# Three weight loads of a fused perceiver block issued from SyncE's queue in place of ScalarE's

**Profiler page.** How to read it: one execution, slowest core, us unless ns; L and a number is a source line. 1 busy time by engine, 2 the same in 40 slices (tenths; PEclk the granted TensorE clock), 3 DMA queues, 4 the chain that set the end, 5 groups by cost and what they waited for, 6 DMA issues and landing times.

```text
span 310.3 us, 5999 instructions
## 1 busy us (share of the span) xinstructions
PE 291.1 (94%) x1938; PEld 221.4 (71%) x1938; DVE 236.9 (76%) x718; ACT 220.5 (71%) x415; POOL 180.8 (58%) x192
## 2 busy tenths in 40 slices
PE   7899999999979989999999979899999977999996
PEld 7587767777757757657656747577779756979894
DVE  4356986778899978977696796799677549787676
ACT  1716799987949976997888858899786224675642
POOL 3642677877859997697998869566865103000000
PEclk9999999999999999999999999999999999899999
DMA  7999869989968999999999979967999990000000
GB/s 224 407 417 329 154 129 144 186 154 152 171 130 151 222 176 201 162 184 188 192 211 190 190 135 202 189 103 142 167 161 178 311 372 17 1 3 2 0 17 18
DMA packets 143552, 51.84 MB, mean 167 GB/s; under 512 B 136473, under 2 KB 139297, under 8 KB 142753
## 3 DMA queue, kind: packets, MB, share of 16 engines
q1 hardware_dynamic: 142416, 49.36, 77.7%
q10 hardware_dynamic: 1104, 2.10, 2.3%
HBM read 17.63 MB, written 0.26 MB: 58 GB/s over the span
## 4 chain that ended last, share of the span: by engine, by line
PE 56%; DVE 13%; POOL 9%; ACT 7%; issue 7%; DMA 6%; SPq 1%; DVEq 0%; POOLq 0%; ACTq 0%
POOL p L1028 7%; PE ps L874 6%; PE ps L1175 6%; PE ps L1147 6%; PE ps L1177 5%; PE ps L1176 5%; PE ps L1149 5%; PE ps L1148 5%; DMA pT<-p 4%; PE ps L893 3%; DVE scores L1470 3%; PE ps L1100 3%; DMA ctxT_s<-in_ctx_turned_dram 2%; ACT scores L1251 2%; ACT p L1258 2%
## 5 line engine op out<-in xcount | busy, mean ns | idle before, releaser
L1028 POOL TENSOR_TENSOR p<-scores,p 128x512 f16<-128x512 f32 x128 | 149.6, 1192 | 51.2 <-ACT p L1258 50.7
L1470 DVE CUSTOM_DVE_ANT_0 scores<-ps,mask_bias,row_max 128x512 f32<-128x512 f32 x96 | 71.8, 748 | 29.5 <-PE ps L1149 28.1
L1175 PE MATMUL ps<-pT,ctx_hi 128*128 128x256 f16 x256 | 70.2, 274 | 2.3 <-DMA pT<-p 2.3
L1177 PE MATMUL ps<-pT,ctx_lo 128*128 128x256 f16 x256 | 69.8, 273 | 0.0
L1176 PE MATMUL ps<-pT,ctx_hi 128*128 128x256 f16 x256 | 69.8, 273 | 0.0
L1258 ACT ACTIVATE p<-scores 128x1024 f16<-128x1024 f32 x64 | 67.6, 1056 | 1.9
L1147 PE MATMUL ps<-ctxT_hi,qs_hi 128*128 128x512 f32 (+1 forms) x128 | 56.7, 443 | 5.7 <-DVE row_max L1470 4.2
L1149 PE MATMUL ps<-ctxT_hi,qs_lo 128*128 128x512 f32 (+1 forms) x128 | 49.5, 387 | 0.0
L1148 PE MATMUL ps<-ctxT_lo,qs_hi 128*128 128x512 f32 (+1 forms) x128 | 49.4, 386 | 0.0
L1251 ACT ACTIVATE scores<-scores,neg_max,q_scale 128x1024 f32<-128x1024 f32 x32 | 39.5, 1234 | 13.1 <-DVE neg_max L1477 12.9
L1175 PEld LDWEIGHTS ps<-pT,ctx_hi 128*128 128x128 f16 x256 | 25.1, 98 | 23.9 <-issue 13.3
(11 more groups left out here) (188 smaller groups left out, 519.6 us busy)
## 6 DMA issues: line engine op xcount, KB each, us to landing
wq_s<-in_L_xattn_Wq_dram SPq DMA_DIRECT2D x4, 512.0 KB, 9.8
ctxT_s<-in_ctx_turned_dram SPq DMA_DIRECT2D x2, 1024.0 KB, 10.1
ctx_s<-in_ctx_dram SPq DMA_DIRECT2D x2, 1024.0 KB, 13.0
wo_s<-in_L_xattn_Wo_dram SPq DMA_DIRECT2D x2, 1024.0 KB, 15.8
pT<-p SPq DMA_TRANSPOSE x128, 3.4
gu_b<-_L_ffn_gate_up_proj_dram SPq DMA_DIRECT2D x4, 512.0 KB, 6.9
down_b__126<-in_L_ffn_down_proj_dram SPq DMA_DIRECT2D x6, 256.0 KB, 8.1
gu_a<-_L_ffn_gate_up_proj_dram ACTq DMA_DIRECT2D x2, 512.0 KB, 5.1
```

Of the source, the lines that this page charges most:

```text
L1028: last = pool.tensor_tensor(p16[:, q, 1, keys], scores[:, q // 2, q % 2 * QUARTER:(q % 2 + 1) * QUARTER][:, keys], p16[:, q, 0, keys], ALU ...
L1175: pe.matmul(u_bank, ch, hi, start=(kb == 0), stop=False)
L1177: mm = pe.matmul(u_bank, cl, hi, start=False, stop=(kb == KB - 1))
L1470: dve.tensor_tensor_reduce(scores[:, h, keys], bank(i % 2), mask_bias[:, b, keys], 1.0, row_max[:, par, i - 1:i] if i % 4 else -MASKED[b], ...
```

**Old kernel.**

| What | Before |
|---|---|
| median time | 312.3 us |
| profiled execution: its time, its span | 312.0 us, 310.3 us |
| TensorE matmul busy | 291.1 us (94%) |
| VectorE busy | 236.9 us (76%) |
| ScalarE busy | 220.5 us (71%) |
| GpSimd busy | 180.8 us (58%) |
| TensorE idle until a transposed tile landed | 2.3 us, 3 times |
| DMA transposes: count, issue to landing | 128, 3.4 us (median) |
| chain that ended last | PE 56%, DVE 13%, POOL 9%, ACT 7%, issue 7%, DMA 6% |

**Task.**

```python
# cross attention: 16 heads of 128, 8 key/value heads, keys of 2048 context rows
h = layernorm(x)
q = h @ Wq;  k = ctx @ Wk;  v = ctx @ Wv
attn = softmax(where(mask, q @ k.T / sqrt(128), -inf))
x = x + (attn @ v) @ Wo
# causal self attention, 16 heads of 16, unit norm, rope on every second head
h = layernorm(x)
q, k, v = split(h @ w_qkv)
x = x + softmax(causal(rope(unit(q)) @ rope(unit(k)).T * q_gain)) @ v @ w_out
# experts: top 2 of 8, softmax over the two router logits
h = layernorm(x)
gate, up = split(h @ gate_up_proj[e] + gate_up_proj_bias[e])
out_e = ((clip(up) + 1) * gate * sigmoid(1.702 * gate)) @ down_proj[e] + down_proj_bias[e]
x = x + sum(score[e] * out_e)
```

**Modification.** The three loads leave ScalarE's body. SyncE issues them in its loop over the pairs: `w_qkv_s` ahead of the transposes of pair 7, and the experts 0 and 1 of `gu_a` ahead of those of the pairs 11 and 13. Each keeps the wait that guards its destination. With one queue for both, the loads and the transposes are issued in one order.

```diff
@@ SyncE
             for a in range(PAIRS):
+                if a == G - 1:
+                    sp.wait_ge(wprime_pe, G)
+                    sp.dma_start(w_qkv_s[:, :, :], w_qkv.rearrange("(c p) n -> p c n", p=P)).then_inc(attn_w_in, 16)
+                if a in (G + 3, G + 5):
+
+                    sp.wait_ge(q_split_ready, G)
+                    gu_load((a - G - 3) // 2)
                 for q in range(4):
                     for piece in range(2):
                         turn(a, q, piece)
@@ ScalarE
             def body(m):
                 if m == 1:
                     act.wait_ge(small_in, 16 * 5)
-                load_beside(m)
                 for i in range(8):
...
-            def load_beside(m):
-
-                if m == G - 2:
-                    act.wait_ge(wprime_pe, G)
-                    act.dma_start(w_qkv_s[:, :, :], w_qkv.rearrange("(c p) n -> p c n", p=P)).then_inc(attn_w_in, 16)
-                if m in (G + 3, G + 5):
-
-                    e = (m - G - 3) // 2
-                    act.wait_ge(q_split_ready, G)
-                    act.dma_start(gu_a[:, e], gate_up[e].rearrange("(c p) n -> p c n", p=P)).then_inc(gu_in[e], 16)
```

**Predicted.** The prediction took TensorE, busy for 94% of the span, to set the pace in the attention loop. It summed 312.3 - 0.1 + 0.1 to about 312.3 us, between 311.4 and 313.5 us.

**After the run.** Change in run time: +0.56%.

The changed kernel is slower: a median of 313.42 us (312.01 to 315.09, 20 runs) against 311.9 us before (310.16 to 313.39, 20 runs), a ratio of 1.0056 with a 95% interval of 1.0035 to 1.0077. All ratios here are of fast runs alone and are not exactly the quotients of the medians; one slow run, 315.54 us, of the kernel in which ScalarE issues `w_qkv_s` late is left out. The profiled execution took 315.08 us, its span 313.3 us.

What follows compares the result with a forecast made beforehand.

Steps and rivals of the forecast that it cites:

- ScalarE wins nothing by losing three issues: ScalarE in the attention loop: removing three DMA issues of 0.4 to 0.5 us each gains 0 us, at most 0.5 us in all.
- A load delays the transposes by some 2.4 us, whichever queue it is in: DMA transposes beside the 768 KB load: four took 5.8 us to land, against 3.4 us as a rule.
- That delay was already paid at the old place, and no wait of TensorE showed there: Old place of the 768 KB load: 2.4 us of delay already paid, no TensorE wait for transposed tiles from 98.5 to 106 us.
- The queue has about 4 us of slack for each pair, 0.5 us for each transpose, so six transposes catch the delay up: SyncE's queue: six transposes, about 0.5 us slack each (4 us over 8), can catch up some 2.4 us on the first quarter.
- The cost on the path is 0 to 0.5 us: TensorE's path in the attention loop: the loads put ahead of the transposes in SyncE's queue cost 0 to 0.5 us.
- The strongest way to end slower: SyncE's queue holds transposes back, only partly caught up: TensorE waits 0.5 us at three loads, 313.8 us; slower by over 0.3%: 0.28.
- the shared queue: SyncE's queue: transposes stand behind the load; follow-up forecast 1.004 or more at the old moment; no separate chance given.

**Why the prediction missed: slack of a whole span was spent in a stretch that had little.**

The main cause of the slowdown: the change puts the load of w_qkv_s (768 KB) beside the DMA transposes of pair 7, near 125 us, where TensorE is already waiting for them: its wait for that pair grew from 0.5 to 2.9 us. With that load alone moved the kernel took 314.19 us, a ratio of 1.0076 (1.0050 to 1.0101); its six runs all had a mean granted clock of 0.988 or 0.989, where the kernel before took 312.6 us, so that about 1.5 us remain at equal clock. With the load in the same queue, but issued near 100 us, it took 311.68 us, 0.9996 (0.9973 to 1.0019). Issued near 122 us by ScalarE in its own queue, it gave TensorE a wait of 2.2 us, the same as from SyncE's queue.

- *ScalarE wins nothing by losing three issues.* Right. The issue of 0.47 us ran beside an activation of 1.06 us, and with the issue gone the next activation still starts 0.96 us after that one.
- *A load delays the transposes by some 2.4 us, whichever queue it is in.* Right. Near 125 us the first two transposes landed after 6.1 and 7.2 us in place of 3.3 and 3.4; the median of the first four was 5.4 us, some 2.1 us more. What the prediction didn't have is that one issue instruction took 3.61 us, 2.3 us more than the same one before. Issued by ScalarE at that moment, the load gave 6.1 and 7.0 us, and an issue instruction of 3.37 us. This agrees with the Trainium skill, page "DMA: Bandwidth & Descriptors", section "Issuing engines are not separate DMA queues": DMAs run on the same 16 DMA engines and interleave, whoever started them, so that another issuer saves only the time of the issue.
- *That delay was already paid at the old place, and no wait of TensorE showed there.* Half right. No wait shows between 98.5 and 106 us, but the transposes of that pair were waited for later: 1.1 us at 111.78 us in the kernel before, 0.5 us in each of two other kernels with the load near 99 us, and none in the five without it. Moving the load gave this back. It lost more at the new place.
- *The queue has about 4 us of slack for each pair, 0.5 us for each transpose, so six transposes catch the delay up.* This is the step that failed. It took the waits of the whole span (63.9 us over 16 pairs) as if each pair had its part. Added up in the traces from the gaps between one issue's end and the next one's start, SyncE's queue had 1.2 us of idle time from the first to the sixth transpose of pair 7 in the kernel before, and 0.3 us of it was still there with the load. So 0.9 us could be caught up, against 3 us counted on (six times 0.5). Two other kernels without a load there had 1.1 and 0.3 us; pair 5 had 2.0 to 3.4 us without a load. After the change the one long issue instruction (2.3 us more) used up the 0.9 us, and the sixth transpose started 9.8 us behind the first in place of 8.4 us, at 135.07 us in place of 132.26 us. GpSimd had finished its data at 132.01 us; only the queue held it.
- *The cost on the path is 0 to 0.5 us.* Mis-sized. TensorE already waited 0.5 us for this very transpose before, so that any delay of it counts in full; afterwards it waited 2.9 us. Of the shift of 3.05 us in the landing of that transpose, between the two profiled executions, 0.8 us was there before the load was issued (the last transpose ahead of it began at 122.40 and 123.21 us). This part is not from the load's new place: half clock at 88.6 us had put the changed kernel behind (ScalarE's instructions near 105 us start 1.9 us later than before), and the wait that is gone at 112 us gave some 1.3 us back. Then 0.65 us came with the load's issue slot and 1.6 us with the slower transposes.
- *What was not in the sum: the clock.* After the wait the granted clock was 0.50 from 139.8 to 143.2 us in the profiled execution, 1.2 GHz in place of 2.4 GHz, which costs about 1.7 us there, an estimate from these rows. But this does not carry the whole result. Among runs with a mean granted clock of 0.998 or more, the median was 310.6 us before (4 of 29 runs) and 312.2 us after (3 of 21). At 0.993 to 0.995 it was 311.9 us (16) and 313.1 us (6), at 0.989 or less 312.6 us (9) and 314.4 us (12). At an equal clock 1.2 to 1.8 us remain, and the lowest of these levels came in 12 of 21 runs in place of 9 of 29. That the wait brings the fall is not shown. The clock fell within or just behind the wait in two traces (waits of 2.9 and 5.8 us) and not in three others (2.2 and 2.2 us with this load alone, 3.2 us with two loads). Other falls, at 88.6 us in the trace after, stand before the load.
- *What the load itself costs, without the clock.* The trace in which ScalarE issues the load late has the full clock up to its end. Against the kernel before, instruction by instruction of ScalarE up to 250 us, it gained 1.3 us near 112 us, lost 1.7 us at pair 7 near 135 us and 0.65 us more near 159 us, where TensorE waited 1.3 us in place of 0.6 us for pair 9. The net loss is 1.1 us in this one trace; its runs at 0.998 or more were 0.7 us slower (311.3 us, 4 runs).
- *The strongest way to end slower: 0.5 us at each of three loads, 313.8 us.* Near the measured 313.42 us in its sum, but by luck, as its parts were not so. The two expert loads together, moved alone, cost 0.22% (0.01% to 0.43%). The load of w_qkv_s, moved alone, cost 0.76% as measured and about 0.5% at equal clock (314.2 against 312.6 us), and it came as one wait of TensorE of 2.2 us, not 0.5 us.

The strongest rival was the shared queue: transposes stuck in line behind a load that ran beside them before. It does not hold as the cause. With w_qkv_s and one expert (1280 KB) put at that moment, ScalarE's own queue gave 315.85 us, 1.0140 (1.0111 to 1.0168), and the shared queue 315.25 us, 1.0103 (1.0061 to 1.0144). With w_qkv_s alone at the new moment, ScalarE's queue gave 1.0024 (0.9996 to 1.0052) and SyncE's 1.0076 (1.0050 to 1.0101), which looks like a part for the shared queue. But the runs from ScalarE's queue were spread over all levels of the granted clock, and those from SyncE's all had the lowest. At that level they took 314.4 us (3 runs) and 314.2 us (6 runs), against 312.6 us before. Whether the shared queue adds something of its own, such as the issue slot of 0.6 us, stays open.

**What to carry to other kernels.**

When a load moves, ask first at what moment it will run, and only then from which queue: here the load slowed the transposes from either queue, and it was paid where they were being waited for. Count both places: the old one gave back 0.5 to 1.1 us of waiting. Read the slack from the stretch where it lands, from issue to issue, and not from a wait summed over the span and divided by the rounds. If the consumer already waits for the transfer there without the load, even by 0.5 us as here, what the queue does not catch up counts in full. And compare runs at equal granted clock before a small ratio is given to a cause.

**What was not expected.**

- A load does not only slow the landing of transposes, it holds their issuer. The issue instruction of one DMA transpose took 3.61 us with the load ahead in its own queue and 3.37 us with the load in ScalarE's queue, against a median of 1.28 us. Why it takes longer no run tested.
- Two loads in a queue of their own held the transposes longer than two loads ahead of them in theirs: a transpose of pair 7 took 10.7 us to land against 7.3 us, and the pair's first six 16.9 us against 13.3 us. This is one trace of each, and ScalarE's ran partly at half clock (138.3 to 145.1 us).
- Half clock was granted at 88.6 us in the changed kernel's trace, at 263.1 us in that of before, and in neither at the other's place. With w_qkv_s alone moved it came at 88.4 and 265.9 us, neither of them behind the wait for pair 7. The fall near 88 us comes before anything that the change touches.
